# Routing, step order and the inverse roots of two norms in a fused attention and mixture-of-experts kernel

## What was changed

The diff does the following. The inverse roots of both norms in the loop (`rs_h`, `rs_1`) are made on ScalarE as exp(-0.5 ln(var + eps)) and no longer by GpSimd's power. The router's bias comes in as a product with one row of ones. `routing` finds the two largest logits straight from PSUM, and writes the expert numbers into the row; the gate is stored as one exponential and turned into weights in `slot_weights`. `stri` and `ones_b` hold 8 in place of 1 and an iota is added, so that the `ranks` products yield the slot number rank * 8 + expert; slots lie interleaved by expert. The router moves from lag 5 to lag 4, `ranks` and `slots_of` from lag 6 to lag 5, the loop is one step shorter, and the order inside the steps changes on all engines. One half of the last batch's row is normalised by VectorE. The small buffers that go or come, and the constants that are set to 8, are left out below.

```diff
@@ -65,7 +65,7 @@
     NG = NT // LDG
     ROW = D + 4
     ROWS = 5
-    TOKEN, FIRST, GATE = D, D + 1, D + 2
+    TOKEN, FIRST, GATE = D, D + 1, D + 3
     WPIECE = 2 * HID // 4
     PIECES = 2 * KC * HID // WPIECE
     assert HALVES == 2 and KC == 2 and BH == 64 and PIECES == HJ == 8 and TT == 4
...
@@ -247,7 +242,7 @@
         acc_in = [sem(f"acc_in{t}") for t in range(TT)]

         UNITS = NT
-        STEPS = UNITS + 5
+        STEPS = UNITS + 4
         NSMALL = 8

         def batch_at(step, lag):
@@ -314,7 +309,7 @@
                 if e >= 2:
                     sp.wait_ge(xg_turned, KC * (e - 1))
                     sp.wait_ge(weights_ready, e - 1)
-                rows = slots[e * CAP:(e + 1) * CAP, :].rearrange("(t p) r -> p t r", p=P)
+                rows = slots.rearrange("(t p e) r -> e p t r", p=P, e=E)[e]
                 if e == 0:
                     for t in range(TT):
                         sp.dma_start(xg[:, 0, t, :], rows[:, t, :]).then_inc(xg_first[t], 16)
...
@@ -411,6 +407,8 @@
                                         ALU.mult).then_inc(kdec_ready, 1)

             def scatter(b, halves):
+                pool.wait_ge(token_set, b + 1)
+                pool.wait_ge(gexp_ready, b + 1)
                 pool.wait_ge(placed, b + 1)
                 if b == 0:
                     pool.wait_ge(pads_out, 16)
@@ -428,24 +426,21 @@
                 if (b := batch_at(step, -3)) is not None and b >= 2:
                     decayed_keys(b)
                 if (b := batch_at(step, 3)) is not None:
-                    pool.wait_ge(x1_stats, b + 1)
                     if b >= 1:
                         pool.wait_ge(row_ready, b)
-                    link(nc.gpsimd.tensor_scalar(rs_1[:, :], mv_1[:, :, 1], LN_EPS, None, ALU.add))
-                    link(nc.gpsimd.tensor_tensor(rs_1[:, :], rs_1[:, :], eps_half[:, 0:2], ALU.pow))
-                    for i in range(2):
+                    pool.wait_ge(x1_stats, b + 1)
+                    pool.wait_ge(rs_1_ready, b + 1)
+                    for i in range(1 if b == NBATCH - 1 else 0, 2):
                         last = nc.gpsimd.tensor_scalar(nb_1[:, i:i + 1], mv_1[:, i, 0:1], rs_1[:, i:i + 1], -1.0, ALU.mult, ALU.mult)
                     last.then_inc(x1_rstd, 1)
-                if step == UNITS + 1:
+                if (b := batch_at(step, 5)) is not None:
+                    scatter(b, [0] if step == UNITS - 1 else range(2))
+                if (b := batch_at(step, 4)) is not None:
+                    pool.wait_ge(row_ready, b + 1)
+                    nc.gpsimd.iota(row[:, b % ROWS, :, TOKEN].bitcast(U32), pattern=[[P, 2]], base=2 * b * P,
+                                   channel_multiplier=1).then_inc(token_set, 1)
+                if step == UNITS:
                     scatter(5, [1])
-                if (b := batch_at(step, 6)) is not None:
-                    scatter(b, [0])
-                if (b := batch_at(step, 2)) is not None:
-                    pool.wait_ge(h_stats, b + 1)
-                    link(nc.gpsimd.tensor_scalar(rs_h[:, :], mv_h[:, :, 1], LN_EPS, None, ALU.add))
-                    nc.gpsimd.tensor_tensor(rs_h[:, :], rs_h[:, :], eps_half[:, 0:2], ALU.pow).then_inc(h_rstd, 1)
-                if (b := batch_at(step, 6)) is not None and b != 5:
-                    scatter(b, [1])


             pool.wait_ge(w_phase, 1)
@@ -544,9 +539,20 @@
             nc.scalar.activation(kfac[:, :], kfac[:, :], ACT.Exp).then_inc(factors_ready, 1)
             first_high(range(5, PIECES))

+            act.wait_ge(consts, 2)
+
+            def inverse_root(rs, mv):
+
+                link(nc.scalar.activation(rs[:, :], mv[:, :, 1], ACT.Ln, bias=ln_eps[:, 0:1]))
+                return nc.scalar.activation(rs[:, :], rs[:, :], ACT.Exp, scale=-0.5)
+
             def pair_exp(b):
-                act.wait_ge(picked, b + 1)
-                nc.scalar.activation(gexp[:, b % 2, :], gdiff[:, b % 2, :], ACT.Exp).then_inc(gexp_ready, 1)
+
+                act.wait_ge(topped, b + 1)
+                for i in range(2):
+                    last = nc.scalar.activation(row[:, b % ROWS, i, GATE:GATE + 1], top[:, i, 0:1], ACT.Exp,
+                                                bias=top[:, i, 1:2], scale=-1.0)
+                last.then_inc(gexp_ready, 1)

             def decay_exp(u):
                 act.wait_ge(log_done, u + 1)
@@ -556,11 +562,6 @@

             decay_exp(0)
             for step in range(STEPS):
-                if (b := batch_at(step, 5)) is not None:
-                    act.wait_ge(row_turned, b + 1)
-                    if b >= 1:
-                        act.wait_ge(router_done, b)
-                    nc.scalar.activation(rowT[:, :, :], ps_r.rearrange("p (k s) -> p k s", k=KC), ACT.Copy).then_inc(rowT_ready, 1)
                 if 0 <= step - 1 < UNITS:
                     act.wait_ge(oT_done, step)
                     if step >= 2:
@@ -570,16 +571,21 @@
                     act.wait_ge(x1_rstd, b + 1)
                     if b >= ROWS:
                         act.wait_ge(rows_out[(b - ROWS) % 2], 64 * ((b - ROWS) // 2 + 1))
-                    for i in range(2):
+                    for i in range(1 if b == NBATCH - 1 else 0, 2):
                         last = nc.scalar.activation(row[:, b % ROWS, i, 0:D], x_all[:, 2 * b + i, :], ACT.Identity,
                                                     bias=nb_1[:, i:i + 1], scale=rs_1[:, i:i + 1])
                     last.then_inc(row_ready, 1)
                 if 2 <= step + 1 < UNITS:
                     diag_queries(step + 1)
-                if (b := batch_at(step, 6)) is not None and b <= 5:
-                    pair_exp(b)
                 if step + 1 < UNITS:
                     decay_exp(step + 1)
+                if (b := batch_at(step, 5)) is not None:
+                    pair_exp(b)
+                if (b := batch_at(step, 4)) is not None:
+                    act.wait_ge(row_turned, b + 1)
+                    if b >= 1:
+                        act.wait_ge(router_done, b)
+                    nc.scalar.activation(rowT[:, :, :], ps_r.rearrange("p (k s) -> p k s", k=KC), ACT.Copy).then_inc(rowT_ready, 1)
                 if (b := batch_at(step, 0)) is not None:
                     act.wait_ge(state_done, b + 1)
                     if b >= 2:
@@ -595,8 +601,14 @@
                         act.wait_ge(h_stats, b)
                     nc.scalar.activation(o_sb[:, 0, :].rearrange("p (h n) -> p h n", h=NH), turned_sums, ACT.Copy
                                          ).then_inc(o_taken[0], 1)
-                if (b := batch_at(step, 5)) is not None and b >= 6:
-                    pair_exp(b)
+                if (b := batch_at(step, 2)) is not None:
+                    act.wait_ge(h_stats, b + 1)
+                    inverse_root(rs_h, mv_h).then_inc(h_rstd, 1)
+                if (b := batch_at(step, 3)) is not None:
+                    act.wait_ge(x1_stats, b + 1)
+                    if b >= 1:
+                        act.wait_ge(x1_rstd, b)
+                    inverse_root(rs_1, mv_1).then_inc(rs_1_ready, 1)
             nc.scalar.preload_act_table_set("gelu_and_others")


@@ -715,52 +727,44 @@
             nc.vector.tensor_tensor(kfac[:, :], ps_a[:, 512:512 + BH], acol[:, 0, :], ALU.add).then_inc(exps_in, 1)
             first_low(range(2, 5))

+            def routing(b):
+                dve.wait_ge(router_done, b + 1)
+                if b >= 1:
+                    dve.wait_ge(gexp_ready, b)
+                for i in range(2):
+                    last = nc.vector.max(top[:, i, :], ps_r[:, i * E:(i + 1) * E])
+                last.then_inc(topped, 1)
+                dve.wait_ge(topped, b + 1)
+                for i in range(2):
+                    last = nc.vector.max_index(topi[:, i, :], top[:, i, :], ps_r[:, i * E:(i + 1) * E])
+                link(last)
+                pair = row[:, b % ROWS, :, FIRST:FIRST + 2]
+                link(nc.vector.tensor_copy(pair, topi[:, :, 0:2]))
+                nc.vector.tensor_tensor(hot[:, :, :, :], iota_e[:, :].unsqueeze(1).unsqueeze(1).broadcast_to([P, 2, 2, E]),
+                                        pair.unsqueeze(3).broadcast_to([P, 2, 2, E]), ALU.is_equal).then_inc(picked, 1)
+                dve.wait_ge(picked, b + 1)
+                link(nc.vector.tensor_reduce(chosen[:, :], hot[:, :, :, :].rearrange("p i k e -> p e (i k)"), AX_X, ALU.add))
+                nc.vector.tensor_tensor(before[:, b + 1, :], before[:, b, :], chosen[:, :], ALU.add).then_inc(counted, 1)
+
+            def last_row_half():
+
+                b = NBATCH - 1
+                dve.wait_ge(rs_1_ready, b + 1)
+                dve.wait_ge(rows_out[(b - ROWS) % 2], 64 * ((b - ROWS) // 2 + 1))
+                nc.vector.tensor_scalar(row[:, b % ROWS, 0, 0:D], x_all[:, 2 * b, :], mv_1[:, 0, 0:1], rs_1[:, 0:1],
+                                        ALU.subtract, ALU.mult).then_inc(half_ready, 1)
+
             def slots_of(b):
```

(145 more changed lines are left out.)

## The program it belongs to

```python
# B=8, S=256, D=256, NH=8, DH=32; E=8 experts, K=2, HID=1024, cap=512, N=2048
def mlstm(q, k, v, ...):                  # q = layernorm(x), k = v = ctx
    ig, fg = gates of concat(q, k, v)
    cs = cumsum(log_sigmoid(fg))
    log_D = where(tril, cs[:, None] - cs[None, :], -inf) + ig
    m = max(log_D, -1)
    C = (q @ k.T / sqrt(DH)) * exp(log_D - m)
    h = (C / (maximum(abs(C.sum(-1)), exp(-m)) + 1e-6)) @ v
    return layernorm(h over D) * ln_scale
def ffn(x, Wr, br, W1, b1, W2, b2):
    topv, topi = top_k(x @ Wr + br, 2); gates = softmax(topv)
    # rank of a token in an expert = number of earlier tokens that chose it; kept if rank < cap
    # per expert: out = gelu(xg @ W1 + b1) @ W2 + b2, weighted by the gate and added back per token
x = x + mlstm(layernorm(x), ctx, ctx)
x = x + ffn(layernorm(x))
```

## Where the time went without the edit

| what | value |
|---|---|
| median of 3 runs | 375.26 us |
| the profiled execution | 373.96 us, span 372.2 us |
| busy: PE, DVE, ACT, POOL | 302.1, 237.4, 195.6, 202.8 us |
| first and last `cmat` product of the loop | 54.6 and 133.8 us |
| last `DMA_INDIRECT` into slots begins / its transfer ends | 160.94 / 164.5 us |
| first `hidden` product of the expert stage | 170.66 us |
| DVE and PE busy between 100 and 130 us | 27.35 and 24.52 of 30 us |
| PE busy between 200 and 300 us | 100.0 of 100 us |

### One profiled run, no edit

One profiled execution on the slowest core, in us unless ns is written; L12 is line 12 of the kernel. 1 busy time (PEld: TensorE's weight loads), 2 busy tenths in 40 slices (PEclk: granted clock), 3 DMA queues, 4 the chain that ended last, 5 costly groups with the idle time before them and its releaser, 6 DMA issues.

```text
span 372.2 us, 6391 instructions
## 1 busy us (share of the span) xinstructions
PE 302.1 (81%) x2161; PEld 255.8 (69%) x2161; DVE 237.4 (64%) x633; ACT 195.6 (53%) x373; POOL 202.8 (54%) x272
## 2 busy tenths in 40 slices
PE   0696589898978762308999999999999999999970
PEld 0564357676666641306999998999989999998960
DVE  6751757999888998403665676765667656675320
ACT  1346556674676530303666665666656566665500
POOL 3460621337655574652833584855948559485670
PEclk9999569999999996555999999999999999999995
DMA  6940292002202212726535543455534542000110
GB/s 194 352 157 2 72 341 69 30 30 86 87 30 69 76 66 80 232 71 236 169 87 178 163 150 123 141 168 170 154 123 143 157 160 75 21 23 14 50 56 14
DMA packets 34248, 43.00 MB, mean 116 GB/s; under 512 B 4354, under 2 KB 27600, under 8 KB 34088
## 3 DMA queue, kind: packets, MB, share of 16 engines
q1 hardware_dynamic: 28648, 32.84, 27.9%
q0 software_dynamic: 4608, 9.53, 7.5%
q10 hardware_dynamic: 960, 0.23, 0.4%
HBM read 30.71 MB, written 14.81 MB: 122 GB/s over the span
## 4 chain that ended last, share of the span: by engine, by line
PE 60%; DVE 15%; issue 6%; POOL 6%; DMA 5%; ACT 3%; SPq 1%; POOLq 0%; DVEq 0%; ACTq 0%
PE ps_s L1116 25%; PE ps_a L1133 11%; PE ps_f L1133 5%; PE ps_o L1133 5%; DMA x_all<-in_x_dram 3%; POOL slots L420 3%; DVE cmat L831 3%; PE ps_x L1095 2%; PE ps_a L1147 2%; DVE x_all L811 1%; PE ps_f L944 1%; PE ps_o L1020 1%; PE ps_s L956 1%; DVE stat L795 1%; ACT row L574 1%
## 5 line engine op out<-in xcount | busy, mean ns | idle before, releaser
L888 DVE TENSOR_TENSOR w_lo<-w_raw,w_hi 128x512 fp32r<-128x512 f32 x56 | 44.7, 798 | 57.3 <-ACT w_hi L622 57.2
L616 ACT ACTIVATE g_f<-ps_s,b_cols 128x512 f32<-128x512 f32 x64 | 44.1, 688 | 63.5 <-PE ps_s L1116 63.2
L895 DVE TENSOR_TENSOR g_lo<-g_f,g_hi 128x512 fp32r<-128x512 f32 x64 | 50.8, 794 | 5.1 <-ACT g_hi L626 5.1
L1116 PE MATMUL ps_s<-x_hi,w_hi 128*128 128x512 f32 x128 | 52.1, 407 | 0.7 <-DVE x_lo L852 0.7
L481 POOL DMA_INDIRECT out_dram<-res,token x32 | 33.7, 1052 | 33.2 <-DVE res L879 26.4
L1116 PE MATMUL ps_s<-x_hi,w_lo 128*128 128x512 f32 x128 | 51.3, 401 | 0.0
L1116 PE MATMUL ps_s<-x_lo,w_hi 128*128 128x512 f32 x128 | 51.3, 400 | 0.0
L471 POOL DMA_INDIRECT acc<-out_dram,token x32 | 34.0, 1063 | 27.3 <-DMA out_dram<-res,token 19.0
L420 POOL DMA_INDIRECT slots<-row,slot_i x32 | 32.5, 1017 | 29.8 <-DVE row L738 22.9
L626 ACT ACTIVATE g_hi<-g_f 128x512 fp32r<-128x512 f32 x64 | 39.8, 622 | 0.3
L622 ACT ACTIVATE w_hi<-w_raw 128x512 fp32r<-128x512 f32 x56 | 34.8, 622 | 0.0
(11 more groups left out here) (214 smaller groups left out, 741.0 us busy)
## 6 DMA issues: line engine op xcount, KB each, us to landing
w_raw<-in_L_ffn_W_dram SPq DMA_DIRECT2D x64, 256.0 KB, 2.9
slots<-pad_row SPq DMA_DIRECT2D x1, 4160.0 KB, 15.6
xg<-slots SPq DMA_DIRECT2D x7, 520.0 KB, 3.9
x_all<-in_x_dram SPq DMA_DIRECT2D x4, 512.0 KB, 9.4
c_all<-in_ctx_dram SPq DMA_DIRECT2D x4, 512.0 KB, 9.9
out_dram<-x_all SPq DMA_DIRECT2D x8, 256.0 KB, 2.2
b_b<-in_L_ffn_b_dram SPq DMA_DIRECT2D x1, 1024.0 KB, 6.4
xg<-slots SPq DMA_DIRECT2D x4, 130.0 KB, 2.2
```

Source lines behind the costliest of these rows:

```text
L616: nc.scalar.activation(g_f[:, g % 3, :], ps_s[:, (g % 2) * CAP:(g % 2 + 1) * CAP], ACT.Gelu, bias=b1_cols[:, g:g + 1]).then_inc(gelu_done, 1)
L888: nc.vector.tensor_tensor(w_lo[(e + 1) % 2][:, j, :], w_raw[:, j, :], w_hi[(e + 1) % 2][:, j, :].bitcast(F32), ALU.subtract).then_inc(w_lo ...
L895: nc.vector.tensor_tensor(g_lo[:, g % HJ, :], g_f[:, g % 3, :], g_hi[:, g % HJ, :].bitcast(F32), ALU.subtract).then_inc(g_lo_ready, 1)
L1116: last = mm(bank, a, b[:, s, k, :], start=(n == 0), stop=(n == 3 * KC - 1))
```

## Measured

Slower: a run takes 7.9% more time than it did.

| what | before | after |
|---|---|---|
| median | 374.7 us (4 runs) | 403.99 us (4 runs, 403.53 to 404.84) |
| ratio after / before | | 1.0785, 95% interval 1.0753 to 1.0817 |
| span of the profiled execution | 372.2 us | 403.1 us |
| `cmat` of unit 1 to `cmat` of unit 5 | 54.57 to 74.12: 19.55 us | 55.68 to 79.39: 23.71 us |
| `cmat` of unit 5 to `cmat` of unit 15 | 74.12 to 133.81: 59.69 us | 79.39 to 163.99: 84.60 us |

The change made the kernel 29.3 us slower by the medians. The two profiled executions differ by 30.9 us in their spans: 29.1 us (4.2 + 24.9) lie in the attention loop from unit 1 on, 1.1 us in the tail (from the last `cmat` to the first `hidden` product), 1.1 us ahead of the `cmat` of unit 1, and none in the expert stage, which took 0.4 us less. From unit 5 to unit 15 two steps of the loop take 16.9 us on average, against 11.9 before.

What follows compares the result with a forecast made beforehand. VectorE paces the attention loop, but TensorE's in-order waits would lengthen it; the TensorE-bound expert part stays. 375.3 + 7.5 (loop) - 2 (tail) = 380.8; predicted 380.5 us, from 373 to 386.

Steps and rivals of the forecast that it cites:

- The wait of the ranks products: Odd loop step: ranks products waiting for picked stand ahead of attend and scores, making 7.0 us from cmat to cmat against 4.8.
- The even step: Attention loop: not under 5.7 us of VectorE work, expected 6.4, as the router waits for ScalarE ahead of attend and scores.
- A period is some 13.4 us, 1.3 longer: Attention loop: an odd step of 7.0 us plus an even one of 6.4, against 12.1 us for two steps before.
- Its count of periods: Attention loop: six odd steps with routing, each making a period 1.3 us longer, plus 7.5 us in all.
- The tail, minus 2 us: Behind the last router product: about nine 0.19 us operations and 0.7 us of roots saved, some work added; net minus 2 us.
- The strongest way to the other side: Attention loop: unseen slack covers the ranks wait, six periods save 1.3 us each, 366 us; faster by over 0.5% had 0.18.

## Looking back

### Why the direction was right and the size wrong

The forecast was 380.5 us, within 373 to 386, slower with a chance of 0.70; measured were 403.99, against 374.7 before. The main cause is the order of TensorE's program in the loop: with the ranks and the router products moved behind other work, and every other part of the change kept, the kernel took 372.34 us, 0.9945 times the time of before. The change had put two waits ahead of attend and scores: the ranks products wait for VectorE's choice of experts (`hot`), the router products for ScalarE's copy of the transposed row. Of the 29.1 us lost in the loop 13.8 stayed when unused products of 512 columns filled both waits (nine in the one, three in the other) and the clock held nearly throughout, and 15.3 went away with the half clock.

- **The wait of the ranks products: right.** The forecast said that after a `cmat` of an odd step VectorE needs 1.22 + 1.08 us until `hot` is there, and that log_decay, turn_back, the state product, attend and scores come only then, 7.0 us from `cmat` to `cmat` where VectorE has work for 5.1. In the trace TensorE idled 2.38 us there. With that hole filled by unused products the clock held, and the odd step took 6.80 us.
- **The even step: right in kind, 0.7 us too short.** 6.4 us were forecast with the router waiting for ScalarE, without a sum behind the figure; at full clock it took 7.13. On the path ahead of attend stand the two bias products, which the forecast counted in the tail only. With them left out, the time from the start of the router's products to attend fell from 1.71 to 0.99 us, which is the size of the gap.
- **"A period is some 13.4 us, 1.3 longer": the step that failed.** It took every TensorE duration from a stretch at full clock and kept them. The period, two steps of the loop, averaged 16.9 us from unit 5 to unit 15, since the granted clock was 0.70 in these steps (0.75 over the loop), where it had been 1.00: attend at 102.6 us took 1.64 instead of 1.09 us, scores at 111.0 us 2.08 instead of 1.13. With both waits filled by unused products the loop lost 13.8 us instead of 29.1 to the kernel before, and the kernel took 388.34 us: 15.3 us of the loop went with the clock. At full clock the period was 13.93 us, so without the clock the 13.4 would have been 0.5 too short. The Trainium skill, "TensorE: Matmul & The Clock Gate", Part 1, says that the throttled clock is the engine's default and that activity lifts it. The trace agrees in that the clock goes between 0.50 and 1.00 and stayed up through most of the loop once the waits were filled. It doesn't show that the holes alone bring it down: the fall at 93 us came ahead of the long hole at 96 us, and with both blocks moved it fell at 112 us though TensorE had been idle for only 0.06 of the 12 us before.
- **Its count of periods was off as well.** The forecast put six longer periods at 1.3 us, 7.5 us in all (the product is 7.8), on steps 5 to 15. The router, now in the even step already at the first batch, held the fifth step too: from the `cmat` of unit 1 to that of unit 5 the kernel needed 4.2 us more (2.7 more with both waits filled). With the router products moved alone this stretch took 19.65 us, against 19.55 before.
- **The tail, minus 2 us: wrong.** It grew by 1.1 us. Behind the last statistics the work did get shorter: from there to the end of the last scatter's issue 13.1 us (180.46 to 193.56) against 14.7 (147.20 to 161.91), so the saved operations and roots are real. But from the last `cmat` to these statistics it took 16.5 us against 13.4. Of these 3.1 us, 1.7 lie ahead of the last joining of the heads (`o_sb`): attend stood behind the wait of the ranks products here too, began 4.48 us after the last `cmat` instead of 1.28, and took 1.98 us at 1.2 GHz instead of 1.09. The other 1.4 lie behind it, where routing of the seventh batch now goes ahead of these statistics and VectorE idled 0.66 us until the router's products, at 1.2 GHz as well, had ended at 176.93 us. The lines are from before, then after:

```profile
135.09 1.09 PE L1020 MATMUL ps_o<-cmat,v_aug 128*64 128x128 f32 x16 [1.17 <-DVE cmat L831]
...
140.52 0.43 DVE L781 TENSOR_TENSOR o_sb<-ps_x,f_sb 128x264 f32<-128x264 f32 x1
```

```profile
168.47 1.98 PE L1026 MATMUL ps_o<-cmat,v_aug 128*64 128x128 f32 x16
...
172.37 0.43 DVE L785 TENSOR_TENSOR o_sb<-ps_x,f_sb 128x264 f32<-128x264 f32 x1 [3.21 <-PE ps_x L1052]
...
177.02 0.25 DVE L735 MAX8 top<-ps_x 128x8 f32<-128x8 f32 x2 [0.66 <-DVE h_sb L806]
```

- **The strongest way to the other side: not borne out.** It was that slack covers the wait of the ranks products, so that VectorE keeps a period of 10.8 us and the kernel takes 366 us. There was no such slack: TensorE idled 2.38 us. Only with both blocks moved was the period 11.5 us, 0.4 under the one before, and the gain 2 us. `cmat` then waited for TensorE's scores in three steps from unit 5 on, for 4.0 us in all, where it had not waited before; two of the three waits (2.1 and 1.4 us) came right behind falls of the clock.

### What to carry to other kernels

Before moving a block to an earlier place in an in-order engine's program, list what stands behind its wait, and add up the time from the wait's release to the next operation that the pace-setting engine needs. Slimming the engine that sets the pace gives nothing when another in-order engine is made to wait for it and then feed it; here everything else in the change, shorter routing among it, bought 2 us once the order was mended, and the change as given cost 29 us. A forecast in which TensorE gets new holes needs a second sum with its durations at half clock: here the clock made the loss in the loop twice what the waits alone cost.

### What the runs showed of the hardware

- Unused products in a wait paid for themselves: nine of 512 columns (2.12 us) in each odd step with ranks products took the kernel from 403.99 to 394.74 us, and three more per even step to 388.34 us, each in one run.
- The busy share of TensorE in the profile didn't say whether the clock would hold. The kernel before had PE busy 16.5 of 20 us from 100 to 120 us, at 1.00; the kernel with both blocks moved had 19.9 of 20 us there and 0.91, as it fell at 112 us:

```profile
100.00:110.00 10.00, 9.94 (x106) 1.00 0.23 78
110.00:120.00 10.00, 10.00 (x98) 0.83 0.19 66
```

  In that kernel the fall comes behind a router block and in the kernel after it does so too, at 93 and at 110 us. But in the kernel with both blocks moved the clock stayed at 1.00 behind the router blocks at 86.6 and 98.2 us. What brings the fall about stays open.
- A product with one row of ones isn't cheaper than one with 128 rows: 0.31 us from start to start for the bias product, 0.27 for each router product (0.54 for two). The Trainium skill, "TensorE: Matmul & The Clock Gate", "Why this matters for your kernels", says of 32 rows that one product takes the same time as with 128; for one row the trace roughly agrees, with 0.31 against 0.27 us.
